# Image head in halves with patches taken straight from the image, and 24 places for the last image's expert weights

**Profiler page.** How to read it: one execution, slowest core, us unless ns; L and a number is a source line. 1 busy time by engine, 2 the same in 40 slices (tenths; PEclk the granted TensorE clock), 3 DMA queues, 4 the chain that set the end, 5 groups by cost and what they waited for, 6 DMA issues and landing times.

```text
span 9630.8 us, 104241 instructions
## 1 busy us (share of the span) xinstructions
PE 6176.6 (64%) x33916; PEld 4252.0 (44%) x33916; DVE 6235.1 (65%) x14589; ACT 2678.7 (28%) x6234; POOL 6692.4 (69%) x7062
## 2 busy tenths in 40 slices
PE   4545355776656765676567765577656765667778
PEld 3433233554335533454335543455335543355456
DVE  6777565667656666667666666567766677566424
ACT  3333221322222322322223222223223222223222
POOL 5777777777777777777777777777777777777000
PEclk7656577888778877788778887788778877788889
DMA  4444325222342225222252224322252223422220
GB/s 151 132 131 138 100 67 190 65 63 70 110 143 61 63 70 181 73 61 73 62 191 61 63 69 141 112 63 62 68 192 62 64 70 98 155 61 63 74 79 7
DMA packets 583624, 905.73 MB, mean 94 GB/s; under 512 B 154256, under 2 KB 307728, under 8 KB 581020
## 3 DMA queue, kind: packets, MB, share of 16 engines
q0 software_dynamic: 225792, 462.87, 17.0%
q1 hardware_dynamic: 357288, 436.19, 13.5%
HBM read 788.36 MB, written 97.26 MB: 92 GB/s over the span
## 4 chain that ended last, share of the span: by engine, by line
POOL 56%; issue 19%; PE 12%; DVE 9%; ACT 2%; DMA 1%; SPq 0%; POOLq 0%; DVEq 0%; ACTq 0%
POOL got L610 56%; PE bank L762 3%; DVE samp L1344 3%; DVE got L1342 2%; PE bank L751 2%; PE bank L690 2%; PE bank L955 1%; PE bank L620 1%; DMA ring<-in_e_w 0%; DVE xt L1560 0%; DVE st L1367 0%; PE back_bank L680 0%; PE bank L858 0%; ACT hT L1036 0%; DVE wide L1237 0%
## 5 line engine op out<-in xcount | busy, mean ns | idle before, releaser
L610 POOL DMA_INDIRECT got<-patch_table,idx x7056 | 6689.9, 948 | 2221.9 <-issue 2149.2
L762 PE MATMUL bank<-rows,wide 128*112 128x129 f32 (+1 forms) x11200 | 1641.5, 294 | 416.0 <-ACT wide L1168 415.6
L762 PEld LDWEIGHTS bank<-rows,wide 128*112 128x112 f32 (+1 forms) x11200 | 1505.8, 192 | 741.9 <-ACT wide L1168 508.2
L1344 DVE TENSOR_REDUCE samp<-got 128x128 f32<-128x4608 f32 x196 | 1553.8, 7928 | 6.7
L1342 DVE TENSOR_TENSOR got<-got,front_bank 128x4608 f32<-128x4608 f32 x196 | 970.3, 4950 | 649.6 <-DMA got<-patch_table,idx 648.4
L1168 ACT ACTIVATE wide<-bank 128x448 f32<-128x448 f32 (+1 forms) x1400 | 741.5, 542 | 1366.0 <-PE bank L751 1362.4
L751 PE MATMUL bank<-uq,flat 128*128 128x448 f16 (+1 forms) x2800 | 1053.6, 377 | 2.4 <-ACT uq L1056 2.4
L1560 DVE SCALAR_TENSOR_TENSOR xt<-bank,share,xt 112x128 f32<-112x128 f32 x1792 | 627.1, 350 | 312.6 <-PE bank L955 261.2
L955 PE MATMUL bank<-c_r_w,u4T 128*112 128x512 f32 x896 | 544.0, 707 | 433.7 <-DVE xt L1560 260.1
L751 PE MATMUL bank<-flat 128*128 128x448 f16 (+1 forms) x1400 | 527.6, 377 | 0.0
L638 PE MATMUL front_bank<-c_w_om,featT 128*128 128x108 f32 x392 | 108.7, 369 | 566.1 <-issue 559.3
(11 more groups left out here) (233 smaller groups left out, 9067.3 us busy)
## 6 DMA issues: line engine op xcount, KB each, us to landing
ring<-in_e_w SPq DMA_DIRECT2D x1024, 256.0 KB
got<-patch_table,idx POOLq DMA_INDIRECT x7056
patch_table<-ring SPq DMA_DIRECT2D x224, 256.0 KB, 2.7
rows<-in_xT SPq DMA_DIRECT2D x8, 1822.0 KB, 9.3
features<-sel SPq DMA_DIRECT2D x8, 1568.0 KB, 5.8
featT<-features SPq DMA_DIRECT2D x196, 64.0 KB
xin<-in_x SPq DMA_DIRECT2D x196, 64.0 KB
x_dram<-x SPq DMA_DIRECT2D x196, 64.0 KB
```

The lines of the kernel that those rows point to most:

```text
L610: pool.indirect_dma_start(got[:, t % 2, k], None, table, bass.IndirectOffsetOnAxis(ap=idx[:, t % 3, k:k + 1], axis=0))\
L762: mm = nc.tensor.matmul(bank[3 + a // 2][0:TT, (a % 2) * V1:(a % 2 + 1) * V1], E[0:k, g % 4, a * TT:(a + 1) * TT], val[0:k, t, :], start=( ...
L1344: V.tensor_reduce(samp[:].rearrange("p (g c) -> p g c", g=GROUPS), got[:, s].rearrange("p (g k) (q c) -> p g c (k q)", g=GROUPS, q=4), AX. ...
```

**Old kernel.**

- median of 3 runs: 9625.45 us (9621.88 to 9629.92)
- profiled execution, its own time: 9632.62 us
- its span: 9630.8 us
- GpSimd busy: 6692.4 us (69%)
- VectorE busy: 6235.1 us (65%)
- TensorE busy: 6176.6 us (64%)
- ScalarE busy: 2678.7 us (28%)
- chain that ended last: GpSimd 56%, issue 19%, TensorE 12%, VectorE 9%

**Computes.**

```python
# layer 0: projection, and the features that give the sampling places
xp = x @ w_in + b_in
h = depthwise_conv3x3(x, dw_w) + dw_b
h = (h - bn_m) * (bn_g / sqrt(bn_v + 1e-5)) + bn_b
h = gelu(h)
offset, mask = h @ w_off + b_off, softmax(h @ w_msk + b_msk)
y = bilinear samples of the padded xp at the offsets, weighted by mask   # then w_out, norms, an MLP
...
# layer 2, ffn: 64 experts, each on one pooled token per image
pooled = einsum('bked,bke->bed', gathered, topv)
h   = gelu(einsum('ebd,edh->ebh', [pooled, 1], weight1))     # 64 x (129 x 512)
out = einsum('ebh,eho->ebo', [h, 1], weight2)                # 64 x (513 x 128)
```

**Change tried.** The first image is loaded in two halves of rows, ahead of the constants; the small constants of the head are loaded from ScalarE's queue. TensorE reads the four corners from the image itself (the staging copies on ScalarE fall away), two tiles at a time, and takes the bias product after both; the mask of inside positions is cast once. VectorE runs the convolution of the first image in halves, makes the bias parts and the norm's scale behind the second tap of the first half; ScalarE makes the gelu in halves, the second after the last patch copy. For the last image the expert weights have 24 places, the 16 new ones in the gathers' buffer; for every image TensorE waits for whole groups of four weights.

```diff
 # SyncE
-                    for name in first_names:
-                        sp.dma_start(cst[name][:], io[name]).then_inc(first_landed, 16)
-                    sp.dma_start(bias_in12, io["bias_in12"]).then_inc(first_landed, 16)
-                    sp.dma_start(interior12, io["interior12"]).then_inc(first_landed, 16)
-                    load_image(0)
+                    sp.dma_start(cst["dw_w"][:], io["dw_w"]).then_inc(half_landed, 16)
+                    sp.dma_start(image[:, 0:HALF_COLS], io["xT"][0][:, 0:HALF_COLS]).then_inc(half_landed, 16)
+                    sp.dma_start(image[:, HALF_COLS:XPAD], io["xT"][0][:, HALF_COLS:XPAD]).then_inc(image_landed, 16)
...
+def slots_of(n):
+    return ALL_SLOTS if n == N - 1 else SLOTS
+        spare = got[:].rearrange("p s k c -> p (s k c)")
+        def slot(n, i):
+            k = i % slots_of(n)
+            return ring[:, k] if k < SLOTS else spare[:, (k - SLOTS) * HID:(k - SLOTS + 1) * HID]
...
 def load_weights(n, i):
-                    if g >= SLOTS:
-                        sp.wait_ge(w_used, g - SLOTS + 1)
+                    if i % slots_of(n) < SLOTS or i >= slots_of(n):
+                        if i >= slots_of(n):
+                            sp.wait_ge(w_used, g - slots_of(n) + 1)
+                        elif g >= SLOTS:
+                            sp.wait_ge(w_used, g - SLOTS + 1)
+                    else:
+                        sp.wait_ge(sampled, TILES)
...
 # TensorE
-                            pe.wait_ge(staged, 2 * (n * POS_TILES + i) + 2)
-                            out = bank[i % 4]
-                            for k, step in enumerate(CORNER):
-                                nc.tensor.matmul(out[:, k * C:(k + 1) * C], stage[:, i % 4, step:step + P],
-                                                 cst["w_in"][:], start=(k == 0), stop=False, skip_group_check=True)
-                            nc.tensor.matmul(out[:], inside[:, i % 4], bias_parts, start=False, stop=True,
-                                             skip_group_check=True).then_inc(projected, 1)
+                            if n or i >= 4:
+                                pe.wait_ge(patch_copied, n * POS_TILES + i - 2)
+                            for h in (i, i + 1):
+                                for k, step in enumerate(CORNER):
+                                    nc.tensor.matmul(bank[h % 4][:, k * C:(k + 1) * C],
+                                                     image[:, h * P + step:(h + 1) * P + step], cst["w_in"][:],
+                                                     start=(k == 0), stop=False, skip_group_check=True)
+                            if n == 0 and i == 0:
+                                pe.wait_ge(bn_ready, 1)
+                                pe.wait_ge(inside_ready, 1)
+                            for h in (i, i + 1):
+                                nc.tensor.matmul(bank[h % 4][:], inside[:, h * P:(h + 1) * P], bias_parts, start=False,
+                                                 stop=True, skip_group_check=True).then_inc(projected, 1)
...
+                            group, full = landed_of(n, QUADS * i)
+                            pe.wait_ge(w_landed[group], full)
                             for q in range(QUADS):
-                                g = n * 2 * EXPERTS + QUADS * i + q
-                                pe.wait_ge(w_landed[g % SLOTS], 16 * (g // SLOTS + 1))
...
 # ScalarE
+                    for name in first_names[1:]:
+                        act.dma_start(cst[name][:], io[name]).then_inc(first_landed, 16)
...
-                    def fill(n, i):
-                        S.copy(stage[:, i % 4], image[:, i * P:i * P + STAGE]).then_inc(staged, 1)
-                        S.copy(inside[:, i % 4], interior12[:, i * P:(i + 1) * P]).then_inc(staged, 1)
+                    S.copy(inside, interior12).then_inc(inside_ready, 1)
...
+                    def feature_half(n, h):
+                        act.wait_ge(conv_done, h + 1)
+                        act.wait_ge(bn_ready, 1)
+                        part = slice(h * HALF_ROWS * W, (h + 1) * HALF_ROWS * W)
+                        S.activation(sel[:, part], wide[:, part], ACT.Gelu, bias=bn_bias[:, 0:1], scale=bn_scale[:, 0:1])\
+                            .then_inc(feat_made, 1)
...
 # VectorE
+                            for h in range(2):
+                                half = conv3[:, h * HALF_ROWS:(h + 1) * HALF_ROWS]
+                                for k in range(9):
+                                    if k == 0:
+                                        dve.wait_ge(image_landed if h else half_landed, 16 if h else 32)
+                                    if h == 0 and k == 2:
+                                        bias_parts_and_norm()
```

More of the change, by code:

```diff
@@ L27 @@
 XPAD = POS + WP + 2
-STAGE = P + WP + 1
+HALF_ROWS = H // 2
+HALF_COLS = (HALF_ROWS + 2) * WP
+HALF_TILES = (HALF_COLS - WP - 1) // P // 2 * 2
 TILES = T // P
@@ L46 @@
 SLOTS = 8
+ALL_SLOTS = 24
 QUADS, PERQ = 4, EXPERTS // 4
@@ L98, in front_at @@
 def front_at(t, k):
-    return gathered_at(t - 3) + k if t else -165 + 0.2 * k
+    return gathered_at(t - 3) + k if t else -185 + 0.2 * k
 class Feed:
@@ L106, in __init__, with project, copy @@
         self.begin = self.load + (20 if n else 12)
[L107 to L112, removed]
+        self.tile = 3.6 if n else 1.3
+        self.tap = 1.6 if n else 1.7
+        self.half = self.begin + 9 * self.tap + 3
+        self.feat = self.begin + (64 * self.tap + 4 if n else self.tile * (POS_TILES + 2) + 0.1)
+    def project(self, i):
+        return self.begin + self.tile * (i + 1.1)
+    def copy(self, i):
+        return self.begin + self.tile * (i - i % 2 + 3 + 0.3 * (i % 2))
 def last_tile_of(n, j):
@@ L173, with landed_of @@
     PLANS.append(Plan(n, PLANS[-1] if n else None))
+def slots_of(n):
+    return ALL_SLOTS if n == N - 1 else SLOTS
+def landed_of(n, i):
+    uses = (n * 2 * EXPERTS // SLOTS if i % slots_of(n) < SLOTS else 0) + i // slots_of(n)
+    return i % slots_of(n) // QUADS, 16 * QUADS * (uses + 1)
 def chunk_view(dram, n, j):
@@ L319, in images @@
         interior12 = xt[0:12, 0:IT].rearrange("p a c -> p (a c)")
-        stage = flat[:, 9 * C:9 * C + 4 * STAGE].rearrange("p (s k) -> p s k", s=4)
+        inside = flat[0:12, 9 * C:9 * C + POS // 2].bitcast(BF16)
         patch = ring[:, 0:4].rearrange("p s (g k c) -> p s g k c", g=GROUPS, k=4)
@@ L337, in images @@
         bn_root, bn_ready = sem("bn_root"), sem("bn_ready")
-        staged = sem("staged")
+        half_landed = sem("half_landed")
+        inside_ready = sem("inside_ready")
+        half_stored = sem("half_stored")
         projected = sem("projected")
@@ L427, in images @@
         pooledT_ready = sem("pooledT_ready", 1)
-        w_landed = [sem(f"w_landed{s}") for s in range(SLOTS)]
+        w_landed = [sem(f"w_landed{s}") for s in range(ALL_SLOTS // QUADS)]
         w_used = sem("w_used")
@@ L484, in load_image, with store_patch, store_half, store_rest @@
                         sp.dma_start(image[:], io["xT"][n]).then_inc(image_landed, 16)
-                    yield -300.0
-                    for name in first_names:
-                        sp.dma_start(cst[name][:], io[name]).then_inc(first_landed, 16)
-                    sp.dma_start(bias_in12, io["bias_in12"]).then_inc(first_landed, 16)
-                    sp.dma_start(interior12, io["interior12"]).then_inc(first_landed, 16)
-                    load_image(0)
+                    def store_patch(n, i):
+                        sp.wait_ge(patch_copied, n * POS_TILES + i + 1)
+                        sp.dma_start(patch_table[ds((n * POS_TILES + i) * P, P), :],
+                                     patch[:, i % 4].rearrange("p g k c -> p (g k c)"))\
+                            .then_inc(patch_stored[i % 4], 16)
+                    def store_half(n, i):
+                        sp.wait_ge(feat_made, 1)
+                        sp.dma_start(feat_dram[:, ds(0, HALF_ROWS * W)], sel[:, 0:HALF_ROWS * W]).then_inc(half_stored, 16)
+                    def store_rest(n, i):
+                        sp.wait_ge(feat_made, 2)
+                        sp.dma_start(feat_dram[:, ds(HALF_ROWS * W, HW - HALF_ROWS * W)], sel[:, HALF_ROWS * W:HW])\
+                            .then_inc(feat_stored, 16)
+                    def store_feat(n, i):
+                        sp.wait_ge(feat_made, n + 2)
+                        sp.dma_start(feat_dram[:, ds(n * HW, HW)], sel[:]).then_inc(feat_stored, 16)
+                    yield -300.0
+                    sp.dma_start(cst["dw_w"][:], io["dw_w"]).then_inc(half_landed, 16)
+                    sp.dma_start(image[:, 0:HALF_COLS], io["xT"][0][:, 0:HALF_COLS]).then_inc(half_landed, 16)
+                    sp.dma_start(image[:, HALF_COLS:XPAD], io["xT"][0][:, HALF_COLS:XPAD]).then_inc(image_landed, 16)
                     for name in names:
@@ L496, in feeds @@
                             yield at.load
```

(145 more changed lines are left out.)

16 lines of the change are left out of this document (9 added, 7 removed).

**Forecast.** The end was taken as set by the head before GpSimd's back-to-back gathers and by the last image's transfer-bound expert stage: 9625 - 13 (head) - 24 (tail) = 9588 us, range 9574 to 9603 us.

**After the run.** About level: a run takes 0.47% less time than it did.

| | before | after |
|---|---|---|
| median | 9624.80 us (6 runs, 9621.88 to 9629.92) | 9577.56 us (6 runs, 9573.60 to 9595.70) |
| profiled execution, its own time | 9632.62 us | 9595.70 us |
| its span | 9630.8 us | 9593.9 us |
| first gather goes out | 72.93 us | 62.62 us |
| last expert stage | 9107.8 to 9216.3: 108.5 us | 9098.3 to 9176.2: 77.9 us |

The ratio of the times is 0.9953 (95% interval 0.9940 to 0.9966): 47 us less by the medians, 37 us less in the pair of profiled executions. The stage is counted from the pooled token on the diagonal, which releases its first matmul, to the start of the row `oe`, with which VectorE closes it.

The account below looks back on a forecast made before the run.

Parts of the forecast that it names:

- a train without waits: GpSimd's 7,056 gathers run back to back, waiting only 70.0 and 2.1 us, so an earlier head moves the end.
- The head, forecast at 13 us: Work before the first gather: without staging copies and with gelu halves, first gather near 60 us instead of 72.93.
- The bias parts still come before the first finished tile: Start of the first image's projection: bias parts are early enough that its start near 15.85 us stays.
- A tile costs 1.40 us: First image's projection: each tile takes 1.40 us when TensorE runs fast.
- 28 tiles in 39 us: First image's projection: 28 tiles counted at 1.40 us each, 39 us together.
- The slow tiles: Start of the first image's projection: slow tiles there add some 2 us.
- the last copy and store: End of the head, before the first gather: last copy and store take 3 us.
- The gelu's hole: First image's projection: the gelu of the whole image makes a hole of 4.79 us; the count assumes gelu in halves.
- The tail, forecast at 24 us: Last image's expert stage: 104 weights left, 27.3 MB, 79 us at 344 GB/s; stage 84 us, 23 to 24 less.
- the 5 us for the gelu between the two products: Last expert stage: about 5 us lost around the hidden gelu, added to 79 us of transfers.
- TensorE's busy time, 70 us: Last expert stage: TensorE's 70 us of work stay below the forecast stage time of 84 us.
- The rival: group waits with eight places stretch an expert stage by 48 us: Image seven's expert stage: 1.5 us more per each of 32 groups, all passed on, about 9636 us; chance of slower 0.02.

Follow-up runs that it names:

- The change's tail alone: The kernel before with only the 24 places and group waits for the expert weights: 9591.90 us against 9624.13 us, ratio 0.9966.
- the head with single waits: The whole change with eight places for the last image and a wait for each expert weight: 9618.31 us against 9631.05 us for the kernel before, ratio 0.9985.

**Why the prediction was right, and where a term was off.**

The main cause: the change takes 47 us off (9624.80 to 9577.56 us), and about two thirds of it lie in the last image's expert stage, which fell from 108.5 to 77.9 us: 16 more weights are loaded ahead, and with 24 places the transfers run on at 349 GB/s in the second product, where eight places gave 250. The change's tail alone took 32 us off (9624.13 to 9591.90 us); the head's part is 13 us by itself (9631.05 to 9618.31 us) and 14 us on top of the tail (9591.90 to 9577.56 us). Within their intervals (20 to 46 us for the tail, 6 to 23 us for the head) the two add up, as the forecast of 9588 us, 13 + 24 us less, had them.

**The gathers carry the head's gain.** The prediction took GpSimd's gathers for a train without waits, so that whatever the head gives up moves the end. It held: after the change GpSimd's idle time is still 2146.1 us of issue gaps, and the wait for patch stores fell from 70.0 to 59.7 us.

**The head, forecast at 13 us.** The first gather came at 62.62 us, forecast for 60: 10 us sooner in the trace. The times give 13 to 14 us, with an interval of 6 to 23, so they cannot tell 10 from 13. That the forecast is this near is in part luck, since errors of its terms cancel. "The bias parts still come before the first finished tile" failed: the bias data landed at 13.88 instead of 9.31 us, TensorE, which had taken the corners of two tiles from 13.90 us on, stood 2.74 us for the norm's bias, and the first bias product came at 20.41 instead of 17.85 us. With the second half of the image sent later the data landed at 11.31 us and the first gather went out at 58.73 instead of 62.62 us; 2.6 of these 3.9 us are the earlier data, so the image ahead of them is a cause of the delay.

"A tile costs 1.40 us" was too dear: two tiles take 2.52 us (35.57 to 38.09), 1.26 us each. The two bias products of a pair now stand side by side, which no run tests as the reason. Against a forecast of 28 tiles in 39 us from 15.85 us on, 26 tiles from 20.41 us on make 33 us: 4.6 us lost and 6.4 us won. The slow tiles were put at 2 us, but two slow pairs alone cost 4.3 us more than fast ones; and the last copy and store took 4.1 us, not 3. The gelu's hole is gone: the second gelu starts at 59.28 us, behind the last patch copy.

**The tail, forecast at 24 us, measured 31 us in the trace and 32 us in time.** The direction and the mechanism were right: the stage was bound by its transfers, and 104 weights left to load, 27.3 MB, took 77.9 us at 350 GB/s, where the forecast had 79 us at 344. The mis-sized term is the 5 us for the gelu between the two products. With 24 places the transfers run on through it: 386 GB/s there, where eight places had let them fall to 258. Twenty-four places that are filled only when the stage begins give 88.3 us; so 10 us of the 31 come from the 16 weights loaded ahead and 20 us from the depth.

Where the depth pays, the forecast did not say: it took the 344 GB/s of a window that is mostly the first product for the whole stage. By the windows before, the gap to 350 GB/s is worth some 1 us at the gelu (5 us at 258) and some 17 us in the second product (59 us at 250). In the second product the code frees a group's four weights together, after its last four matmuls, which with eight places is half the ring. That this is the reason was not tested by itself, but the first product fell in the same way, from 351 to 266 GB/s, when it was made to wait for groups of four with eight places. The forecast also took TensorE's busy time, 70 us, for work that stays below the transfers; after the change the same work is 51.2 us busy, and that at a lower granted clock (0.64 in place of 0.76), so some 20 us of the 70 had been waiting. That did no harm, since TensorE was not the limit.

The Trainium skill, "DMA: Bandwidth & Descriptors", section "Anatomy of one DMA", gives a DMA some 2 us of fixed cost beside its bytes, mostly for the completion; its fit is for GpSimd's path. This case agrees in kind on SyncE's path: the last patch store of the first image, 256 KB, takes 2.00 us before and 2.23 us after from its issue to its landing, and its bytes alone, at the 350 GB/s of the deep ring, would be 0.75 us; that leaves 1.3 to 1.5 us, with other transfers under way.

**The rival: group waits with eight places stretch an expert stage by 48 us.** The mechanism is real, the size was not. With eight places for the last image too, group waits made its stage 123.2 us, and single waits 107.1 us: 16 us over 32 groups, 0.5 us each and not 1.5. In the earlier images the change has exactly these waits, and there they do not show: image seven's expert stage, which the fixed order spreads over the gathers, took 156.1 us before and 155.1 us after. With the change's head and eight places it took 155.3 us with single waits and 154.4 us with group waits. The windows of this stage, in this order:

```profile
8143.50:8299.60 156.10, 92.68 (x730) 45.68 (x729) 88.57 (x149) 25.29 (x59) 118.22 (x125) 0.71 0.79 260
8130.70:8285.80 155.10, 78.07 (x730) 41.04 (x729) 88.15 (x149) 25.29 (x59) 117.31 (x125) 0.60 0.79 261
8123.30:8278.60 155.30, 91.03 (x730) 43.72 (x729) 88.75 (x149) 25.27 (x59) 117.13 (x124) 0.74 0.79 261
8114.90:8269.30 154.40, 76.20 (x729) 39.92 (x729) 88.23 (x150) 25.25 (x58) 116.86 (x124) 0.60 0.81 262
```

**What stays open.** The traced pair differs by 37 us, the medians by 47. The profiled execution after the change is the slowest of its six. In the pair the first gather comes 10 us sooner, the gather train is 3 us shorter, the last expert stage 31 us shorter; but from the last gather to that stage it takes 4 us more (193.6 and 197.8 us), and behind the stage 3 us more. The first of these is not the group waits' doing alone, since the head with single waits has 197.4 us; with group waits at eight places it was 201.5 us. From first to last gather the trace after takes 8837.6 us, the one before 8841.0 us, but the kernels with parts of the change took 8823.2 to 8830.8 us. The difference is mostly in the gathers' own busy time, 6689.9 us before and 6673.6 us in the shortest train, for the same 7056 gathers. Why it varies, and whether the timed runs before and after differ in it, no run here settles.

**What to carry to other kernels.**

When weights stream through a ring, ask first whether the transfers ever slow down; the depth that carries them over the consumer's pauses, and over places that come free in groups, can be worth more than the preload (20 us and 10 us here). Waiting for a whole group saves instructions, but with only two groups of places it cost 16 us in one stage; with six the transfers kept 349 to 350 GB/s, though single waits with 24 places were not run beside it. When one part of a change shows no gain by itself, look in its trace for a second part that takes the gain back before calling it useless.

**What was not expected of the hardware.**

TensorE's busy time in a stage that waits for transfers is no lower bound. Before, the 128 matmuls of the first product were 41.1 us busy and followed each other at 0.34 us (74 in 25.26 us), though the granted clock was 1.00. Eight of the same matmuls on weights that had all landed took 1.06 us, 0.13 us each, in the stage after the change, with the clock at 0.98. Two matmuls use one weight, and 2 x 0.34 us is near the 0.74 us that its 262 KB take at 353 GB/s, so the 0.34 us fit the pace of the weights' arrival, shown as work. The two rows, before and after:

```profile
9117.30 25.26 PE L858 MATMUL bank<-ring,diag 128*32 128x512 f32 x74 [0.28 <-DMA ring<-in_e_w]
9105.40 1.06 PE L908 MATMUL bank<-ring,diag 128*32 128x512 f32 x8 [1.68 <-DMA ring<-in_e_w]
```

TensorE's start-up is part of the head. In two kernels with the same head the norm's bias was ready at 19.71 and 19.80 us, yet the first gather went out at 60.76 and 64.00 us. The granted clock between 20 and 40 us was 0.83 of full speed in the one and 0.66 in the other. In the second it stood at 0.50, the 1.2 GHz level, from 21 to 31 us, where sixteen corner products take 3.78 us, and at 1.00, the 2.4 GHz level, from 34 to 40 us, where they take 2.05 us. In the trace of the whole change the profile gives 1.00 from 20 to 40 us, yet there too the pairs of tiles at 21.37 and 26.05 us take 3.78 us. So the profile's clock does not show every slow stretch of the head; the rows' own durations do.

The way of waiting changes TensorE's clock over the whole kernel. All timed runs with group waits have a mean granted clock of 0.759 to 0.764, all with single waits 0.775 to 0.782. In image seven's expert stage it is 0.60 and 0.74 with the change's head and eight places. In these two kernels TensorE stands idle for expert weights 192 times, 539 us in all, with group waits, and 401 times, 287 us in all, with single ones. No time is lost by it in image seven's stage (154.4 and 155.3 us); elsewhere no run separates its cost from that of the waits.
